# Audio tower: the wide part of x transposed by DMA as two 16-bit planes in six of eight batches

## The edit

In batches 2 to 7 the wide part no longer goes through TensorE and PSUM. GpSimd copies its 16-bit halves into two planes, SyncE's queue issues a DMA transpose for each plane, and GpSimd interleaves the two results into xt. ScalarE and VectorE then take xa_hi and xa_lo from xt. There are three x buffers in place of two. The seven loads of small columns are issued from ScalarE's queue after the relus of batches 2 to 5. The loops over pairs of batches on all engines are written out.

```diff
@@ SyncE @@
-            load_x(0, 0)
-            load_x(1, 1)
...
+            def next_x(b):
+                if b >= X_BUFS:
+                    sp.wait_ge(x_tr, b - X_BUFS + 1)
+                if b - X_BUFS >= ON_PE:
+                    sp.wait_ge(x_halves_ok, 2 * (b - X_BUFS - ON_PE + 1))
+                load_x(b, b % X_BUFS)
+
+            def transpose_frames(b):
+                m = b - ON_PE
+                for half in range(2):
+                    sp.wait_ge(x_halves_ok, 2 * m + half + 1)
+                    if m > 0:
+                        sp.wait_ge(xt_ok, m)
+                    sp.dma_start_transpose(xt_halves[:, half, :].rearrange("c (j p) -> c j p", p=P),
+                                           x_halves[:, half, :]).then_inc(xt_in, 16)
+            next_x(0)
+            next_x(1)
...
+            next_x(2)
+            next_x(3)
+            transpose_frames(2)
+            next_x(4)
+            transpose_frames(3)
...
+            next_x(7)
+            transpose_frames(6)
...
+            transpose_frames(7)
@@ GpSimd @@
+            def split_frames(b):
+                m, v = b - ON_PE, b % X_BUFS
+                pool.wait_ge(x_in[v], 16 * X_DMAS * (b // X_BUFS + 1))
+                for half in range(2):
+                    if m > 0:
+                        pool.wait_ge(xt_in, 32 * (m - 1) + 16 * (half + 1))
+                    words = xin[v][:, 0:NB - 1, 0:P].bitcast(U16).rearrange("p j (n two) -> p j n two", two=2)
+                    pool.tensor_copy(x_halves[:, half, 0:P * (NB - 1)].rearrange("p (j n) -> p j n", n=P),
+                                     words[:, :, :, half])
+                    rest = xin[v][0:XROWS[-1], NB - 1, 0:P].bitcast(U16).rearrange("p (n two) -> p n two", two=2)
+                    pool.tensor_copy(x_halves[0:XROWS[-1], half, P * (NB - 1):], rest[:, :, half])\
+                        .then_inc(x_halves_ok, 1)
+
+            def join_frames(b):
+                m, u = b - ON_PE, b % 2
+                pool.wait_ge(xt_in, 32 * (m + 1))
+                if m > 1:
+                    pool.wait_ge(x_lo_ok, b - 1)
+                words = xt[u][:, :].bitcast(U16).rearrange("p (n two) -> p n two", two=2)
+                for half in range(2):
+                    last = pool.tensor_copy(words[:, :, half], xt_halves[:, half, :])
+                last.then_inc(xt_ok, 1)
+
+            pool.wait_ge(x_clear, 1)
+            split_frames(2)
+            for b in range(3, B):
+                join_frames(b - 1)
+                split_frames(b)
+            join_frames(B - 1)
@@ TensorE: transpose_x, context_products @@
+                if b < ON_PE:
+                    for j in range(NB):
+                        last = nc.tensor.transpose(xa_ps[:, P * j:P * j + XROWS[j]], xin[v][0:XROWS[j], j, 0:P],
+                                                   ident[0:XROWS[j], 0:XROWS[j]])
+                    last.then_inc(xa_tr, 1)
...
+                            if b >= ON_PE and ready is x_hi_ok:
+                                pe.wait_ge(xa_hi_ok, b + 1)
@@ ScalarE: frames_hi, columns @@
                 nc.scalar.activation(xb_hi[u][:, 0:NP], xb_ps, ACT.Copy).then_inc(x_hi_ok, 1)
+                if b >= ON_PE:
+                    act.wait_ge(xt_ok, b - ON_PE + 1)
+                    nc.scalar.activation(xa_hi[u][:, 0:NPX], xt[u][:, 0:NPX], ACT.Copy).then_inc(xa_hi_ok, 1)
...
+            for b in range(1, B):
+                if b + 1 < B:
+                    frames_hi(b + 1, (b + 1) % 2)
+                relu(b)
+                if 2 <= b < 2 + KC:
+                    load_columns(b - 2)
@@ VectorE: frames_lo @@
+                if b >= ON_PE:
+                    dve.wait_ge(xa_hi_ok, b + 1)
+                    last = nc.vector.tensor_tensor(xa_lo[u][:, 0:NPX], xt[u][:, 0:NPX],
+                                                   xa_hi[u][:, 0:NPX].bitcast(FP32), ALU.subtract)
+                last.then_inc(x_lo_ok, 1)
```

More of the change, by code:

```diff
@@ L40 @@
 X_DMAS = 5
+X_BUFS = 3
+ON_PE = 2
 HB = 2 * PB
@@ L89, in tower_kernel @@
         fc2_t = sb("fc2_t", [P, KC, CH])
-        xin = [sb(f"xin{u}", [P, NB, XW]) for u in range(2)]
+        xin = [sb(f"xin{v}", [P, NB, XW]) for v in range(X_BUFS)]
+        x_halves = sb("x_halves", [P, 2, NB * P], U16)
+        xt_halves = sb("xt_halves", [P, 2, NB * P], U16)
+        xt = [sb(f"xt{u}", [P, NB * P]) for u in range(2)]
         xa_hi = [sb(f"xa_hi{u}", [P, NPX + 1], F32R) for u in range(2)]
@@ L184, in tower_kernel @@
         fc_in = sem("fc_in")
-        x_in = [sem(f"x_in{u}") for u in range(2)]
+        x_in = [sem(f"x_in{v}") for v in range(X_BUFS)]
+        x_halves_ok, xt_in, xt_ok = sem("x_halves_ok"), sem("xt_in"), sem("xt_ok")
+        x_clear = sem("x_clear")
         out_done = sem("out_done")
@@ L283, in load_x @@
                   .then_inc(x_in[u], 16)
-            load_x(0, 0)
-            load_x(1, 1)
-            sp.dma_start(bias_c[:, :], tok_b.rearrange("(p a) -> p a", a=1)).then_inc(bias_in, 16)
-            sp.wait_ge(x_tr, 1)
-            load_x(2, 0)
-            sp.dma_start(interp2, consts[:, 0:P]).then_inc(cst_in, 16)
-            sp.dma_start(half2, consts[:, P:2 * P]).then_inc(half_in, 16)
-            sp.dma_start(fc1_rows[:, :, :], fc1_w.rearrange("(k p) c -> p k c", p=P)).then_inc(fc_in, 16)
@@ new lines, in _ @@
+            next_x(0)
+            next_x(1)
+            sp.dma_start(bias_c[:, :], tok_b.rearrange("(p a) -> p a", a=1)).then_inc(bias_in, 16)
+            next_x(2)
[3 more added lines that the diff above has]
+            transpose_frames(3)
+            sp.dma_start(interp2, consts[:, 0:P]).then_inc(cst_in, 16)
+            next_x(5)
+            transpose_frames(4)
+            sp.dma_start(fc1_rows[:, :, :], fc1_w.rearrange("(k p) c -> p k c", p=P)).then_inc(fc_in, 16)
@@ L307, in transpose_z @@
+            next_x(6)
+            transpose_frames(5)
+            sp.dma_start(fc2_rows[:, :], fc2_w).then_inc(fc_in, 16)
+            next_x(7)
+            transpose_frames(6)
+            sp.dma_start(half2, consts[:, P:2 * P]).then_inc(half_in, 16)
+            transpose_frames(7)
             def transpose_z(b):
@@ L441, in transpose_w, with transpose_x @@
                                     wb[:, par, :, :].rearrange("p s n -> p (s n)"), ident).then_inc(wt_tr, 1)
-            def transpose_x(b, u, turn):
-                pe.wait_ge(x_in[u], 16 * X_DMAS * (turn + 1))
-                if not (isinstance(b, int) and b == 0):
+            def transpose_x(b):
+                v = b % X_BUFS
+                pe.wait_ge(x_in[v], 16 * X_DMAS * (b // X_BUFS + 1))
+                if b > 0:
                     pe.wait_ge(x_lo_ok, b)
-                for j in range(NB):
[L448 to L452, removed]
+                if b < ON_PE:
[3 more added lines that the diff above has]
+                    last.then_inc(xa_tr, 1)
+                for j in range(NB):
+                    last = nc.tensor.transpose(xb_ps[:, P * j:P * j + ROWS[j]], xin[v][0:ROWS[j], j, P:XW],
                                                ident[0:ROWS[j], 0:ROWS[j]])
@@ L488, in context_products @@
                         elif par == 0 and w is w_hi and isinstance(b, int) and b == 0:
-                            transpose_x(1, 1, 0)
+                            transpose_x(1)
                     last.then_inc(y_mm, 1)
@@ L499, in _ @@
             transpose_w(0)
-            transpose_x(0, 0, 0)
+            transpose_x(0)
             pe.wait_ge(w_hi_ok, 1)
@@ L504, in _ @@
             context_products(0, 0)
[L505 to L510, removed]
+            for b in range(1, B):
+                if b + 1 < B:
+                    transpose_x(b + 1)
+                context_products(b, b % 2)
             pe.wait_ge(fc_in, 32)
@@ L781, in frames_hi @@
             def frames_hi(b, u):
-                if isinstance(b, int) and b == 0:
-                    act.wait_ge(xa_tr, 1)
+                if b < ON_PE:
+                    act.wait_ge(xa_tr, b + 1)
                     nc.scalar.activation(xa_hi[u][:, 0:NPX], xa_ps, ACT.Copy).then_inc(xa_hi_ok, 1)
                 else:
[L786 to L789, removed]
+                    act.wait_ge(y_mm, 2 * b - 2)
                 act.wait_ge(x_tr, b + 1)
@@ L792, in frames_hi, with load_columns @@
                 nc.scalar.activation(xb_hi[u][:, 0:NP], xb_ps, ACT.Copy).then_inc(x_hi_ok, 1)
+                if b >= ON_PE:
+                    act.wait_ge(xt_ok, b - ON_PE + 1)
+                    nc.scalar.activation(xa_hi[u][:, 0:NPX], xt[u][:, 0:NPX], ACT.Copy).then_inc(xa_hi_ok, 1)
+            def load_columns(k):
+                act.dma_start(fc1_bias[:, k:k + 1], fc1_b[P * k:P * k + P].rearrange("(p a) -> p a", a=1))\
+                   .then_inc(col_in, 16)
+                if k < 3:
+                    dst, src = ((gamma_c[:, :], tok_gamma), (beta_c[:, :], tok_beta), (fc2_bias[0:CH, :], fc2_b))[k]
```

(19 more changed lines are left out.)

## The computation

```python
# x: (B=8, L=750, D=80); W: (128, 400); T = 746 output frames for each batch
g = x[:, idx, :].reshape(B, 746, 400)                  # five neighbouring frames side by side
y = relu(einsum('blk,ok->blo', g, W) + b)
mean, var = y.mean((0, 1)), y.var((0, 1))              # over all batches and frames
h = (y - mean) * rsqrt(var + EPS) * gamma + beta
h = h + attn(layernorm(h))                             # softmax(z z^T) z, each batch by itself
h = h + ffn(layernorm(h))                              # Haar halves, two products, gelu
```

## Baseline

| | before |
|---|---|
| median of 3 runs | 197.34 us |
| the profiled execution | 196.38 us, span 194.6 us, granted clock 0.998 |
| busy, share of the span | PE 95%, DVE 69%, ACT 64%, POOL 22% |
| 24 to 30 us | PE 6.00, ACT 2.73, DVE 3.99, POOL 0.00 us busy, DMA share 0.37 |
| chain that ended last | PE 82%, of it L483 (products of this stage) 16%, L448 1%, L452 1% |
| ScalarE, one xa_hi (L789) | 478 ns |
| VectorE, one xa_lo (L989) | 534 ns |
| SyncE's queue, issue of one batch's five loads (medians) | 394 + 346 + 373 + 373 + 396 ns |
| transposes of x on TensorE | first at 5.9 us, last at 36.9 us |
| first stage ends in the chain | L483 until 45.1 us |

### Profiler output for the unedited kernel

How to read it: one execution, slowest core, us unless ns; L and a number is a source line. 1 busy time by engine, 2 the same in 40 slices (tenths; PEclk the granted TensorE clock), 3 DMA queues, 4 the chain that set the end, 5 groups by cost and what they waited for, 6 DMA issues and landing times.

```text
span 194.6 us, 4286 instructions
## 1 busy us (share of the span) xinstructions
PE 185.7 (95%) x1394; PEld 162.2 (83%) x1394; DVE 134.6 (69%) x472; ACT 123.7 (64%) x265; POOL 42.8 (22%) x64
## 2 busy tenths in 40 slices
PE   7799999998999999899999999999999999999991
PEld 2699999995569989789989899899899899677651
DVE  1465555555886199878787887988956607688893
ACT  3554544434777777668769588476685679399440
POOL 2000000001322375272481562422020200020000
PEclk9999999999999999999999999999999999999999
DMA  5573433000000432509345134004003000013436
GB/s 140 118 180 53 92 70 68 0 0 2 0 2 3 82 80 67 100 3 99 64 30 105 34 71 91 2 0 81 0 16 68 0 3 0 0 60 100 158 113 203
DMA packets 34216, 11.46 MB, mean 59 GB/s; under 512 B 27128, under 2 KB 34136, under 8 KB 34200
## 3 DMA queue, kind: packets, MB, share of 16 engines
q1 hardware_dynamic: 33510, 10.61, 25.4%
q10 hardware_dynamic: 690, 0.65, 1.0%
HBM read 3.48 MB, written 3.06 MB: 34 GB/s over the span
## 4 chain that ended last, share of the span: by engine, by line
PE 82%; DVE 9%; ACT 3%; issue 2%; DMA 1%; SPq 1%; POOL 0%; DVEq 0%; ACTq 0%
PE bank L632 28%; PE bank L483 16%; PE bank L612 6%; PE bank L666 5%; PE bank L593 4%; PE bank L594 4%; PE bank L592 4%; PE bank L431 3%; PE bank L653 3%; PE bank L654 2%; DMA zt<-z_split 1%; PE bank L570 1%; PE bank L448 1%; PE bank L452 1%; PE bank L725 1%
## 5 line engine op out<-in xcount | busy, mean ns | idle before, releaser
L632 PE MATMUL bank<-z,e 128*128 128x129 f32 (+3 forms) x576 | 71.5, 274 | 0.0
L632 PEld LDWEIGHTS bank<-z,e 128*128 128x128 f32 (+3 forms) x576 | 68.2, 187 | 0.4
L853 ACT ACTIVATE e<-bank,shift_c 128x746 f32<-128x746 f32 (+5 forms) x48 | 29.6, 620 | 24.9 <-PE bank L594 14.5
L797 ACT ACTIVATE y<-bank,bias_c 128x373 f32 (+1 forms) x16 | 9.2, 572 | 18.5 <-PE bank L483 18.5
L862 ACT ACTIVATE e<-bank 128x640 f32<-128x640 f32 (+4 forms) x40 | 19.2, 481 | 2.4 <-PE bank L612 2.2
L593 PE MATMUL bank<-zt 128*128 128x373 f16 (+2 forms) x72 | 20.6, 286 | 0.1
L594 PE MATMUL bank<-zt 128*128 128x373 f16 (+2 forms) x72 | 20.6, 286 | 0.0
L925 ACT ACTIVATE g<-bank,fc_bias 128x374 f32<-128x374 f32 x32 | 15.7, 579 | 7.4 <-PE bank L654 7.3
L592 PE MATMUL bank<-zt 128*128 128x373 f16 (+2 forms) x70 | 19.5, 286 | 0.9 <-DMA zt<-z_split 0.9
L612 PE MATMUL bank<-ident,e 128*128 128x128 f32 (+3 forms) x120 | 20.1, 276 | 0.2 <-ACT e L853 0.2
L877 ACT ACTIVATE n<-h,ln_off,ln_rstd 128x128 f32<-128x128 f32 x48 | 20.0, 487 | 0.0
(11 more groups left out here) (152 smaller groups left out, 332.8 us busy)
## 6 DMA issues: line engine op xcount, KB each, us to landing
out<-r SPq DMA_DIRECT2D x7, 256.0 KB
xin<-in_x SPq DMA_DIRECT2D x8, 160.0 KB
out<-r SPq DMA_DIRECT2D x7, 117.0 KB
xin<-in_x SPq DMA_DIRECT2D x8, 74.4 KB
xin<-in_x SPq DMA_DIRECT2D x16, 32.0 KB
fc_rows<-in_L_ffn_fc_w SPq DMA_DIRECT2D x1, 256.0 KB, 3.0
out<-r ACTq DMA_DIRECT2D x1, 256.0 KB
xin<-in_x SPq DMA_DIRECT2D x8, 29.2 KB
```

The source lines that it names most:

```text
L632: last = nc.tensor.matmul(o_ps[0:cols, par, j * (C + 1):(j + 1) * (C + 1)], e[0:rows, k, tile_cols(i):tile_cols(i) + cols], z[zu][0:rows, ...
L853: nc.scalar.activation(e[:, i, tile_cols(i):T], s_flat[i % 2][:, upper(i)], ACT.Exp, bias=shift_c[:, :]).then_inc(e_ok, 1)
```

## A guess before measuring

TensorE was taken to bound the first stage, at 4.61 us a batch. Saving 0.32 us in six batches gives 1.9 us, less 0.4 us for late planes: 195.8 us, range 194.8 to 198.6 us.

## Timing with the edit

Slower: a run takes 3.9% more time than it did.

The changed kernel takes 204.12 us (median of 4 runs, 203.45 to 204.96) against 197.22 us before: ratio 1.0387, 95% interval 1.035 to 1.0423. It is slower by 6.9 us.

What follows compares the result with a forecast made beforehand.

Steps and rivals of the forecast that it cites:

- six times three transposes: First stage, TensorE: three wide transposes hold it 0.32 us a batch; removing them in six batches gains 1.9 us.
- The ring: First stage, batches 2 to 7: split, two DMA transposes, join, then next split; about 4.5 us against TensorE's 4.3.
- At half the size I estimate 0.65 and 2.1 us: First stage, DMA transposes of 384 columns: 0.65 us to issue, 2.1 to land; double size takes 1.2 and 2.5.
- A deficit of 0.2 us in each of five further rounds is covered: First stage: batch 2 joined near 14.6 us, about 2 us ahead of need, covers 0.2 us lost each round.
- has 1.9 us of load issues plus 1.3 us in 4.3 us: First stage, SyncE's queue: 1.9 us of load issues plus 1.3 us more, within a batch of 4.3 us.
- The strongest way to the other side: First stage: transposes behind loads land a microsecond or more late; ring 5.5 us, products near 43 not 41.3, kernel 199 us.

## Review

### Why the prediction was wrong

The prediction was 195.8 us, with 194.8 to 198.6 us for the range; the kernel took 204.12 us. The main cause is that the new way of a batch of x (split, two DMA transposes, join, then the next split) takes 5.90 us where TensorE needs a batch each 4.3 us, so the first stage, which all else waits for, ends at 50.1 us in place of 45.1. The second is that the changed instruction count of TensorE moved the loads of its program code (16 KB each) onto the DMA transposes of z in the attention stage, for whose result zt TensorE waits: 3.5 us in the profiled execution.

- **TensorE bounds the stage, and six times three transposes are worth 1.9 us: right.** With one of the two DMA transposes left out, TensorE no longer waited for the joined wide part xt, and the stage ended at 42.7 us against 44.6 with all wide parts on TensorE: 1.9 us.
- **The ring has its parts in series and its pace decides: right in kind.** The chain of the changed kernel that ended last runs through them from 9.7 to 44.9 us.
- **"At half the size I estimate 0.65 and 2.1 us" for issue and landing: this is the step that failed.** They measured 1.20 and 2.3 to 2.4 us. The issue did not scale with width at all (1.21 us for 768 columns, 1.20 for 384), and the ring has it ahead of the second landing. The parts added up to 4.35 us; with 0.64 us more for the issue, 0.2 for the landing and 0.16 for the split they are the 5.4 us of an undisturbed turn. The mean is 5.9 because one turn took 6.97 us, where a transpose landed in 3.9 us with a load of program code beside it, and the others up to 6.05 us, with landings of up to 2.8 us and waits for the queue. That the two issues count in series was shown by leaving one out: the shortest turn fell from 5.37 to 4.06 us, the mean from 5.90 to 4.37. The Trainium skill, page "DMA: Bandwidth & Descriptors", section "Anatomy of one DMA — SWDGE (gpsimd) path", puts a fixed cost of about 2.0 us on each DMA issued by GpSimd, whatever its size; the landings here, issued on SyncE's queue, agree in kind: 2.4 us for 384 columns and 2.5 for 768.
- **"A deficit of 0.2 us in each of five further rounds is covered" by 2 us of lead: wrong in both.** The first join was done at 15.35 us, not 14.6, and there was next to no lead: VectorE had its low part xa_lo ready at 16.64 us, and TensorE, which needs that before it transposes the narrow part of the next batch, started there at 16.79 us. The deficit was 1.6 us a round, 8 us over five rounds, and the stage ended 7.4 us later than the 42.7 us it needs where TensorE does not wait for xt.
- **SyncE's queue "has 1.9 us of load issues plus 1.3 us in 4.3 us": wrong.** It has 2.3 us of x loads, 2.5 of transposes and about 0.6 of other loads: 5.4 to 5.6 us. With two sets of planes, which let the transposes of one batch overlap the join of the other, this held the pace at 5.33 us and the kernel at 202.75 us.
- **The strongest way to the other side** (a transpose behind a load lands a microsecond or more late, a ring of 5.5 us, 199 us) had the right place, but not the reason. Behind loads of x the transposes landed in 2.3 to 2.8 us, and the one of 3.9 us had a code load beside it. Issue, landing and split at their measured sizes take the ring to 5.4 us without it. It also took 41.3 us for the start of the last batch's products; in the kernel before they start at 40.97 us.
- **What was not in it at all:** that the change would touch the attention stage. In the changed kernel the code loads of TensorE (16 KB each) came 1.8 to 2.1 us behind the issue of z in five batches, and there z landed in 3.6 to 4.6 us in place of 2.8. With 174 small instructions more in the kernel before and nothing else, TensorE's wait for zt rose from 0.9 to 2.9 us and the time by 2.0%, to 200.30 us. In the changed kernel with 84 instructions more, the wait fell from 3.6 to 1.0 us and the time from 204.12 to 202.19. So a ring fast enough was not enough by itself: with one transpose for each batch the first stage was 2.4 us shorter than before, z still landed late, and the kernel took 197.59 us, ratio 1.0017 (0.9971 to 1.0062). Both mended at once was not run; a first stage of 42.7 us and a rest of 150.0 us would give a span of 192.7 us against 194.6 before, an estimate from these two runs.

By medians, the code loads beside z hold about 1.9 us of the 6.9 us, by what the 84 instructions gave back, and the late first stage the other 5. In the profiled executions it was 3.5 of 8.5; executions of the changed kernel differ by 1.5 us among themselves, so the shares are rough. Rivals that fell: the place of the tensors in SBUF, the third buffer, the columns on ScalarE and the written-out loops (all kept, 197.27 us), and the number of transposes issued earlier (twelve idle ones ahead of attention, 195.92 us, z in 2.8 us). TensorE's granted clock was 0.50, the level of 1.2 GHz, from 25 to 28 us of the changed kernel, and 1.00, 2.4 GHz, from 28 us on; before it fell, TensorE had stood still for 2.47 us until 23.75 us. The chain does not pass through TensorE there, so this shows no part in the time.

### What to carry to other kernels

Before work is moved from a full engine to a way through other engines and DMAs, add up one turn of that way with every issue and landing at the durations measured for the nearest size, unscaled, and compare it with the time that the full engine needs; do the same for the queue that issues all of it. Count the lead from the first instruction of the full engine that needs the result. A DMA on which an engine waits closely can be delayed by a load of program code, and any change in an engine's instruction count moves those loads: when a stage that the change does not touch becomes slower, look where the instruction queues' packets stand against its transfers.

### What the runs showed of the hardware

- A DMA transpose from SBUF to SBUF on SyncE's queue takes 1.20 us to issue at 384 columns and 1.21 to 1.23 at 768, and 2.3 to 2.4 against 2.5 to 2.8 us to land.
- One load of 16 KB of code beside a pair of such transposes made them land up to 1.8 us later (4.6 against 2.8 us), with a tail at 9 to 19 GB/s where the transfers otherwise run at over 200. Over 200 GB/s on the core's 16 DMA engines are about 13 GB/s for each, an estimate, so one engine held up by the load would fit that tail; no trace here shows which engine carried it, so this stays open. How late it makes them varied: a load 0.3 to 0.9 us behind the issue of the pair gave 2.8 to 3.9 us, one 1.8 to 2.1 us behind it gave 3.6 to 4.6 (up to 4.9 with one x transpose for each batch), and one 3.3 us behind it gave 2.8 us for the first of the pair and 4.5 for the second.
- Beside a code load an issue on SyncE's queue can take longer too: a pair of z transposes 3.45 us in place of 2.55, a small load in the first stage 1.86 us in place of 0.57.
- The place of code loads follows the number of instructions: 84 more on TensorE, all ahead of the attention stage, moved them by 4 to 8 us against z.
